# Extra PSUM banks for sequences that run alone, and reciprocal sums spread by float16 products, in a two-layer decoder

**Trace summary.** The page is one execution under the profiler, slowest core; times in us unless marked ns, Lnnn a source line. Parts: engine busy times, 40 slices in busy tenths (PEclk is TensorE's granted clock), DMA queues, the critical chain, the costliest instruction groups (busy, mean ns, idle before and its releaser), DMA issues.

```text
span 1511.1 us, 33917 instructions
## 1 busy us (share of the span) xinstructions
PE 1391.4 (92%) x13590; PEld 786.0 (52%) x13590; DVE 1287.0 (85%) x1969; ACT 1039.4 (69%) x1888; POOL 451.4 (30%) x519
## 2 busy tenths in 40 slices
PE   7888989999999999999989878999999999989997
PEld 5564555463464554554443444555555555555654
DVE  7999999989699888969797899986889898969743
ACT  3445375674856847675787689996899798979431
POOL 3433052413432513222332340341241413132310
PEclk8999999999999999999999999999999999999999
DMA  6313123201102011002310003202112020202020
GB/s 227 108 57 99 43 65 90 59 16 43 37 15 79 16 40 45 17 2 71 112 47 30 15 2 130 61 2 47 47 29 53 24 74 2 61 1 47 15 57 28
DMA packets 52940, 76.04 MB, mean 50 GB/s; under 512 B 7728, under 2 KB 22576, under 8 KB 52272
## 3 DMA queue, kind: packets, MB, share of 16 engines
q1 hardware_dynamic: 52784, 73.87, 17.1%
HBM read 38.98 MB, written 9.44 MB: 32 GB/s over the span
## 4 chain that ended last, share of the span: by engine, by line
PE 48%; DVE 32%; ACT 10%; issue 6%; POOL 2%; DMA 1%; ACTq 0%; DVEq 0%; POOLq 0%
PE bank L202 17%; PE bank L1195 5%; DVE mix_NM L1084 5%; DVE ssm_HS L1554 3%; PE bank L997 3%; PE bank L538 3%; PE bank L1221 2%; PE bank L546 2%; PE bank L526 2%; PE bank L982 2%; DVE ssm_HS L1560 2%; PE bank L561 2%; PE bank L957 1%; PE bank L499 1%; DVE attn_NM L687 1%
## 5 line engine op out<-in xcount | busy, mean ns | idle before, releaser
L1057 ACT ACTIVATE mix_P<-bank 128x512 f32<-128x512 f32 x256 | 142.4, 604 | 44.3 <-PE bank L982 43.7
L1084 DVE TENSOR_REDUCE mix_NM<-bank 128x2 f32<-128x512 f32 x256 | 162.9, 683 | 7.4 <-PE bank L957 6.9
L1313 POOL TENSOR_TENSOR ffn_room<-ffn_room 128x512 f32<-128x512 f32 x64 | 93.8, 1467 | 239.0 <-ACT ffn_room L1252 177.8
L737 POOL TENSOR_SCALAR_AFFINE_SELECT cross_P<-cross_P 128x256 f32<-128x256 f32 x128 | 89.9, 712 | 234.7 <-ACT cross_P L646 234.6
L1554 DVE TENSOR_TENSOR_SCAN ssm_HS<-ssm_DA,ssm_DD 128x1024 f32<-128x1024 f32 x64 | 150.6, 2353 | 3.1 <-ACT ssm_DD L1505 1.6
L737 POOL TENSOR_SCALAR_AFFINE_SELECT attn_P<-attn_P 128x256 f32<-128x256 f32 x128 | 85.5, 680 | 198.9 <-ACT attn_P L646 198.8
L1502 ACT ACTIVATE ssm_DA<-ssm_Z,A_T 128x255 f32<-128x255 f32 x256 | 111.7, 499 | 2.6 <-DVE ssm_HS L1554 2.1
L1925 PE MATMUL bank<-ident 128*128 128x256 bf16 x712 | 104.3, 286 | 0.5 <-DVE XR L719 0.5
L646 ACT ACTIVATE attn_P<-bank 128x384 f32<-128x384 f32 x128 | 64.0, 500 | 43.4 <-PE bank L527 43.2
L646 ACT ACTIVATE cross_P<-bank 128x384 f32<-128x384 f32 x128 | 62.5, 488 | 41.3 <-PE bank L527 41.0
L1560 DVE TENSOR_TENSOR ssm_HS<-ssm_HS,ssm_CS 128x1024 f32<-128x1024 f32 x64 | 81.7, 1276 | 1.0
(11 more groups left out here) (404 smaller groups left out, 4025.4 us busy)
## 6 DMA issues: line engine op xcount, KB each, us to landing
attn_stack<-attn_P SPq DMA_DIRECT2D x96, 128.0 KB, 2.5
cross_stack<-cross_P SPq DMA_DIRECT2D x96, 128.0 KB, 2.4
ffn_room<-f_gate SPq DMA_DIRECT2D x4, 1024.0 KB, 5.4
XR<-x SPq DMA_DIRECT2D x8, 512.0 KB, 7.1
ffn_room<-f_up SPq DMA_DIRECT2D x4, 1024.0 KB, 5.4
ffn_room<-f_down SPq DMA_DIRECT2D x4, 1024.0 KB, 5.7
x_mid<-XR SPq DMA_DIRECT2D x8, 512.0 KB, 3.0
XR<-x_mid SPq DMA_DIRECT2D x8, 512.0 KB, 3.8
```

Source lines behind the costliest of these rows:

```text
L737: nc.gpsimd.affine_select(out=diagonal, in_=diagonal, compare_op=ALU.is_ge, fill=0.0, base=0, pattern=[[0, 2], [1, P]], channel_multiplier ...
L1057: nc.scalar.activation(self.p[h % 8], bank[b4[h % 2]][:, :], ACT.Exp, scale=HD2 ** -0.5).then_inc(s["p_ready"], 1)
L1084: nc.vector.tensor_reduce(self.nm[:, t, 16 * i + 2 * g:16 * i + 2 * g + 2], bank[b4[u % 3]][:, :].rearrange("p (c k) -> p c k", c=2), AX.X ...
L1313: nc.gpsimd.tensor_tensor(self.inter[q % 2][:, 512 * (g % 2):512 * (g % 2) + 512], self.sg[g % 2], self.up[g % 2], ALU.mult).then_inc(s["i ...
```

**Timings so far.**

| | before |
|---|---|
| time, median of 3 runs | 1515.82 us (1512.69 to 1517.13) |
| the profiled execution's own time | 1512.86 us |
| its span in the profile | 1511.1 us |
| TensorE matmul busy | 1391.4 us, 92% |
| VectorE busy | 1287.0 us, 85% |
| ScalarE busy | 1039.4 us, 69% |
| GpSimd busy | 451.4 us, 30% |
| chain that ended last | PE 48%, DVE 32%, ACT 10%, issue 6%, POOL 2% |

**Reference program.**

```python
x = x + _L0_attn_ref(_layernorm(x), Wq, bq, ...)      # 16 heads of 32, causal softmax attention
x = x + _L0_xattn_ref(_layernorm(x), ctx, ctx)        # 32 heads of 16 over 8 KV heads
x = x + _L0_ffn_ref(_layernorm(x), gate, up, down)    # block-quantised gated feed-forward
x = x + _L1_attn_ref(_layernorm(x), Wx, ...)          # a scan over states
x = x + _L1_xattn_ref(_layernorm(x), ctx, ...)        # 16 heads of 32, causal cross-attention
x = x + _L1_ffn_ref(_layernorm(x), W, gate_w, A, B)   # linear layer plus the two best of 8 low-rank experts

# the attention's core, in both sublayers of 16 heads
attn = softmax(scores); out = einsum('bhqk,bhkd->bhqd', attn, v)
# the last sublayer
out  = x @ W.T
topk_w, topk_idx = top_k(softmax(x @ gate_w.T), 2)
wmat = (topk_w / sum(topk_w)) * 16                    # scattered over the 8 experts
lora = einsum('etr,eor->to', einsum('th,erh->etr', x, A) * wmat, B)
return out + lora
```

**Modification.**

1. The rows of ones that make the sums now hold 2^-12, and each sum is made twice, eight rows apart. VectorE takes the reciprocal as before, then multiplies it with a column `low_rows` and subtracts, which leaves the float16 high parts on the first rows and the remainders on the others. Eight float16 products of the whole array with a constant `spread` (filled with 2^-12) take the place of 32 strip products in float32 in each sequence. GpSimd makes the two constants at the start.
2. Sequence 0 of the first attention and the last sequence of the cross-attention write the transposed scores of their heads to three and four banks in turn in place of one.
3. The last sequence of the last sublayer has three more banks: its second transposed block has one of its own, and each of the two output sums has one. The 24 products with `f_w` are issued before the transpose of the expert weights. Its store is cut in two.
4. In the expert weights, a multiplication by 16 is folded into the next operation. Some padding buffers change size.

The strings of turns are the same.

```diff
+SUMS = 2.0 ** -12
+        spread = sb(top, "spread", [P, 2 * DC, P], F16)
+        low_rows = sb(top, "low_rows", [P, 4])
-            own(nc.gpsimd.memset(ones_of_four[:, 0, :], 1.0))
+            own(nc.gpsimd.memset(ones_of_four[:, 0, :], SUMS))
+            own(nc.gpsimd.memset(ones_of_four[:, 0, 2 * DC + 1:4 * DC], 0.0))
-                own(nc.gpsimd.memset(ones_of_four[:, i, i:i + 1], 1.0))
+                own(nc.gpsimd.memset(ones_of_four[:, i, i:i + 2 * DC + 1:2 * DC], SUMS))
+            own(nc.gpsimd.memset(spread[:], 0.0))
+            own(nc.gpsimd.memset(low_rows[:], 1.0))
+            for first, keep in ((0, -2 * DC), (2 * DC, 4 * DC - 1)):
+                own.wait()
+                own(nc.gpsimd.affine_select(out=spread[:].rearrange("p a (j d) -> p a j d", j=4), ..., fill=SUMS, base=-first,
+                                            pattern=[[-1, 2 * DC], [-32, 4], [0, 32]], channel_multiplier=1))
+                own(nc.gpsimd.affine_select(out=low_rows[:], ...))
...
+                self.low_part, self.halves = (self.rc[:, P:S].bitcast(F16)[:, P * i:P * i + P] for i in range(2))
+            def head_bank(self, n, h):
+                alone, banks = self.wide
+                return banks[h % len(banks)] if n == alone else self.b[0]
...
-                        b = self.b[0]
+                        b = self.head_bank(n, h)
...
                     pe.wait_ge(self.r_ready, n + 1)
                     banks.take(b)
                     for i in range(2 * TT):
-                        for j in range(4):
-                            at = 32 * j + 2 * TT * half + i
-                            last = nc.tensor.matmul(bank[b][32 * j:32 * j + 32, i * P:(i + 1) * P],
-                                                    ident[:, at:at + 1].broadcast_to([P, HD1]), self.rc[:, 0:P],
-                                                    start=True, stop=True)
+                        last = nc.tensor.matmul(bank[b][:, i * P:(i + 1) * P], spread[:, 2 * TT * half + i, :],
+                                                self.halves, start=True, stop=True)
...
-                nc.vector.reciprocal(self.rc[:, 0:P], bank[self.b[2]][:, 0:P]).then_inc(self.r_ready, 1)
+                own(nc.vector.reciprocal(self.rc[:, 0:P], bank[self.b[2]][:, 0:P]))
+                own.wait()
+                own(nc.vector.tensor_scalar(self.low_part, self.rc[:, 0:P], low_rows[:, 0:1], None, ALU.mult))
+                own.wait()
+                nc.vector.tensor_tensor(self.halves, self.rc[:, 0:P], self.low_part, ALU.subtract
+                                        ).then_inc(self.r_ready, 1)
...
+            def bank_of_rows(self, n, t):
+                return self.alone[0] if n == B - 1 and t else self.b
+            def bank_of_sum(self, n, t):
+                return self.alone[1 + t] if n == B - 1 else self.b
...
+                if n == B - 1:
+                    for t in range(TT):
+                        for half in range(2):
+                            yield
+                            self.pe_rows(banks, n, t, half)
                 yield
                 pe.wait_ge(s["hw_ready"], n + 1)
                 banks.take(b)
...
                 for t in range(TT):
-                    for half in range(2):
-                        yield
-                        if half == 0:
-                            banks.take(b)
-                        product(bank[b][:, :], [(xt(k, t), self.f_w.view(lambda t_: t_[:, k, :]))
-                                                for k in (2 * half, 2 * half + 1)], start=(half == 0), stop=False)
+                    if n < B - 1:
+                        for half in range(2):
+                            yield
+                            self.pe_rows(banks, n, t, half)
                     pe.wait_ge(s["hwt_ready"], n + 1)
-                    product(bank[b][:, :], [...], start=False).then_inc(s["y_ps"], 1)
+                    product(bank[self.bank_of_sum(n, t)][:, :], [...], start=False).then_inc(s["y_ps"], 1)
...
-                step(nc.vector.tensor_scalar(m2, m2, 16.0, None, ALU.mult))
-                step(nc.vector.tensor_tensor(wm, t2, wide(m2), ALU.mult))
+                step(nc.vector.scalar_tensor_tensor(wm, t2, 16.0, wide(m2), ALU.mult, ALU.mult))
...
+                wide=(0, (0, 3, 4)))                                   # first attention
+                              ..., before=attn, wide=(2 * B - 1, (4, 0, 1, 3)))   # cross-attention
+            lora = Experts(l1, 7, (3, 0, 1), row1, f_w, f_ag, f_b, first_choice)
...
+            else:                                                      # store of the last sequence
+                for t in range(TT):
+                    sp.wait_ge(lora.s["x_done"], TT * n + t + 1)
+                    sp.dma_start(out[n, t * P:(t + 1) * P, :], row1(n)[:, t, :]).then_inc(stored[(B + n) % 5], 16)
```

More of the change, by code:

```diff
@@ L240, in make_constants @@
                                         base=0, pattern=[[-1, P]], channel_multiplier=1))
+            own(nc.gpsimd.memset(spread[:], 0.0))
+            own(nc.gpsimd.memset(low_rows[:], 1.0))
+            for first, keep in ((0, -2 * DC), (2 * DC, 4 * DC - 1)):
+                own.wait()
+                own(nc.gpsimd.affine_select(out=spread[:].rearrange("p a (j d) -> p a j d", j=4),
+                                            in_=spread[:].rearrange("p a (j d) -> p a j d", j=4),
+                                            compare_op=ALU.not_equal, fill=SUMS, base=-first,
+                                            pattern=[[-1, 2 * DC], [-32, 4], [0, 32]], channel_multiplier=1))
+                own(nc.gpsimd.affine_select(out=low_rows[:], in_=low_rows[:], compare_op=ALU.is_ge, fill=0.0, base=keep,
+                                            pattern=[[32 if first else -32, 4]], channel_multiplier=-1 if first else 1))
+            for width in (2, 1):
+                own.wait()
+                own(nc.gpsimd.tensor_tensor(low_rows[:, 0:width], low_rows[:, 0:width], low_rows[:, width:2 * width], ALU.add))
             own.wait()
@@ L369, in __init__ @@
             def __init__(self, name, banks, x, wq, wk, wv, wo, buffers, bq=None, bk=None, bv=None, bo=None, context=None,
-                         context_ready=None, before=None, weights=None):
+                         context_ready=None, before=None, weights=None, wide=(0, (0,))):
                 self.b, self.x, self.context, self.context_ready = banks, x, context, context_ready
@@ L379, in __init__ @@
                 self.weights = weights
+                self.wide = wide
                 self.ql_ps = sem(f"{name}_ql_ps") if bq is not None else None
@@ L555, in pe @@
                     b = self.b[half]
+                    if n == 0 and half == 0:
+                        pe.wait_ge(done_pool, 30)
                     pe.wait_ge(self.r_ready, n + 1)
@@ L645, in act @@
                             act.wait_ge(self.pv_done, (m - 8) // 4 + 1)
-                        nc.scalar.activation(self.p[h % 8][:, :], bank[self.b[0]][:, 0:S + P], ACT.Exp,
+                        nc.scalar.activation(self.p[h % 8][:, :], bank[self.head_bank(n, h)][:, 0:S + P], ACT.Exp,
                                              scale=HD1 ** -0.5).then_inc(self.p_ready, 1)
@@ L691, in dve @@
                 dve.wait_ge(self.pv_done, DC * n + DC)
-                nc.vector.reciprocal(self.rc[:, 0:P], bank[self.b[2]][:, 0:P]).then_inc(self.r_ready, 1)
+                if n == 0:
+                    dve.wait_ge(done_pool, 30)
+                own(nc.vector.reciprocal(self.rc[:, 0:P], bank[self.b[2]][:, 0:P]))
+                own.wait()
+                own(nc.vector.tensor_scalar(self.low_part, self.rc[:, 0:P], low_rows[:, 0:1], None, ALU.mult))
+                own.wait()
+                nc.vector.tensor_tensor(self.halves, self.rc[:, 0:P], self.low_part, ALU.subtract
+                                        ).then_inc(self.r_ready, 1)
                 for half in range(2):
@@ L880, in __init__ @@
                 self.nm = sb(st, "mix_NM", [P, TT, 32])
-                self.nq = sb(st, "mix_NQ", [32, 2, S], F16)[:, 0, :]
+                self.nq = sb(st, "mix_NQ", [32, S], F16)[:, :]
                 self.rs = sb(st, "mix_RS", [P, TT, 8])
@@ L1602, in build, with __init__ @@
         class Experts:
-            def __init__(self, st, b, x, f_w, f_ag, f_b, first_choice):
-                self.b, self.x = b, x
+            def __init__(self, st, b, alone, x, f_w, f_ag, f_b, first_choice):
+                self.b, self.alone, self.x = b, alone, x
                 self.f_w, self.f_ag, self.f_b, self.first_choice = f_w, f_ag, f_b, first_choice
@@ L1625, in pe @@
                     pe.wait_ge(self.norm.xn_ready, TT * n + t + 1)
-                    banks.take(b)
+                    rb = self.bank_of_rows(n, t)
+                    banks.take(rb)
                     for c in range(DC):
```

(61 more changed lines are left out.)

**Estimate beforehand.** TensorE was taken to bound most of the span (busy 92%, 48% of the chain). Spreading 11 us, cross-attention banks 2 us and last sublayer 4 us sum to 17 us, rounded to 16: 1500 us, between 1491 and 1509.

**Outcome.** About level: a run takes 0.18% less time than it did.

| | before | after |
|---|---|---|
| time, median of 20 runs | 1516.8 us (1512.69 to 1520.34) | 1513.7 us (1510.27 to 1518.56) |
| ratio after / before | | 0.9982 (0.9973 to 0.9990) |
| the profiled execution's own time | 1512.86 us | 1513.78 us |
| span in the profile | 1511.1 us | 1512.1 us |

The change makes the kernel 2.7 us faster (1.5 to 4.1 us, the ratio on 1516.8 us); 1500 us was predicted, between 1491 and 1509. The profiled execution of before was 3.9 us quicker than its kernel's median, that of after was at its own. A position that stands later in the second trace is therefore partly the luck of the first one, and the worth of a change is taken from the timed runs.

The account below looks back on a forecast made before the run.

Parts of the forecast that it names:

- Shorter spreading products save 1.35 us of TensorE in each sequence: Spreading of reciprocals: eight float16 products take 0.53 us where 32 float32 strips take 1.88 us, 1.35 us less a sequence.
- Eleven of the twenty microseconds saved by shorter products reach the end: Spreading over sixteen sequences: net of VectorE's added operations, 11 us of a possible 20 us counted as gain.
- the products stand on the chain of waits: Spreading products: their 32 strips, 1.88 us a sequence, were said to stand on the chain that TensorE holds for 48%.
- Two operations on VectorE cost 0.45 us where the sequence waits, nothing where TensorE has other work, and where VectorE is full no more than the gain: Between reciprocal and products: 0.45 us added; net gain 0.9 us where waiting, 1.35 us with other TensorE work, near nothing where VectorE is full.
- strongest way to a slower time: Added VectorE operations delay its following turns, TensorE's saving falls into waits: 0.5 us a sequence and more, 1522 us; slower: chance 0.03.
- The end gains 6 us: 4 in the last sublayer and the store, 2 in the cross-attention's heads: Last sequences: more banks save 2 us in cross-attention heads; moved products, second transposed block and split store save 4 us.
- the moved products would run past the wait that they fill: Last sublayer: 24 products behind 20 idle ones take 5.2 us, overshooting the expert-weight wait by about 3.5 us.
- Extra banks for the first sequence bring nothing: First sequence of the first attention: no gain from extra banks, since VectorE is full with weight quantisation there.

**Why the forecast was too large by 13 us.**

The forecast was 1500 us, 16 us less than before; the change took 2.7 us off. The main cause of the measured outcome: the two halves of the change work against each other. The extra banks, the reordered products and the split store for the last sequences, run alone, take 7.0 us off (5.0 to 8.9). The float16 spreading, run alone, adds 1.1 us (1.7 less to 3.8 more) where it was to take 11 us off. The sum would be 5.9 us less; 2.7 us less was measured (1.5 to 4.1). The three intervals allow for that gap. Whether the two parts also interact stays open; the granted clock, below, differs by enough to make such a gap.

**Shorter spreading products save 1.35 us of TensorE in each sequence.** Right as a size: the 32 float32 strip products of a sequence took 1.88 us, the eight float16 ones take some 0.61 us.

**Eleven of the twenty microseconds saved by shorter products reach the end.** This is the step that failed: with its two VectorE operations paid for, the spreading was to take 11 us off, and alone it took none off (1.1 us more). That the products stand on the chain of waits was right, and not at one sequence alone: in the trace of before they hold it for 22.9 us, in 13 of 16 sequences. What was wrong was to take time on that chain for time that can be gained, with a discount by feel. When a link gets shorter, another wait that ended a little earlier takes its place. With float16 strips in place of float32 ones, and nothing else changed, the products' time on the chain fell to 1.6 us and the kernel was only 6.8 us faster (4.1 to 9.6). What reads the products is VectorE's multiplication, and in the trace of before VectorE stood idle for them for 6.8 us in all 32 multiplications, because it waits mostly for the first half of the products and often has work of other sequences in between. That number could have been read beforehand. That it equals the measured gain is in part luck: the interval is wide, and 1.3 us of the idle time stayed. That it is a ceiling is not shown, since TensorE's own later work also comes earlier.

**Two operations on VectorE cost 0.45 us where the sequence waits, nothing where TensorE has other work, and where VectorE is full no more than the gain.** Too small, and charged in the wrong place. They take 0.286 and 0.292 us, and the products are released 1.61 us after the reciprocal starts in place of 0.96 us. With both operations taken out of the float16 spreading (so that the remainders are left out and each reciprocal counts twice), the kernel was 6.1 us faster, 0.38 us a sequence, about two thirds of the operations' own length: nearly all that the shorter products gain. VectorE is busy 86% of the changed kernel, and its reciprocals and the operations behind them hold the chain for 15.3 us in place of 2.9 us. The prediction had named this loss as its strongest way to a slower time and gave a slower time a chance of 0.03. The Trainium skill, "VectorE: DVE Perf Modes", section on the TRN2 errata, has a formula for a float32 tensor_tensor, (N + 151) / 0.96 ns, from which an estimate for 128 columns is 0.291 us; the trace agrees with 0.292 us for the subtraction, which reads float32 and writes float16.

**The constants were left out of the sum.** GpSimd spends some 4.5 us more at the start, and its memsets then collide with VectorE. With the constants made and never read the kernel took 1.4 us more (0.2 less to 3.0 more), so a loss is likely but not shown, and a VectorE operation of 64 columns took 1.76 us in place of 0.19 us. The Trainium skill, "SBUF — State Buffer", section "Who interferes with whom", says that VectorE and GpSimd share a pair of ports, that VectorE's tensor_scalar can take that pair, and that the one that issues first keeps it for its whole instruction. The trace agrees: the tensor_scalar was held back while a memset of 3.75 us for two ran beside it, and the 2048-column tensor_tensor beside the same memsets kept its 2.29 us. By that page a tensor_tensor with both inputs in SBUF meets only a GpSimd instruction that reads SBUF; 2.29 us in both kernels agrees.

The account can be checked at one place. 6.8 us less from shorter products and 1.4 us more for the constants give 5.4 us less for the float16 spreading without its two VectorE operations; 5.0 us less was measured (2.7 to 7.3). The 6.1 us of the two operations are the difference of two measurements and check nothing by themselves, and with intervals this wide a part of the fit is luck.

**The end gains 6 us: 4 in the last sublayer and the store, 2 in the cross-attention's heads.** Right in the sum: the banks alone measured 7.0 us. For the heads, the time from the last sequence's first scores to its reciprocal is 19.8 us in both kernels with the extra banks and 20.9 to 21.3 us in the five without, all at full clock: 1.1 to 1.5 us in place of 2. The last sequence's stretch in the last sublayer went from 20.97 to 16.53 us and the store from 4.4 to 3.7 us, so 5.1 us in place of 4. About 1 us of that is the clock: with the spreading alone the clock happened not to fall in that wait, and the stretch took 19.9 us without the extra banks, so that the order and the banks by themselves are worth 3.4 us there. That the moved products would run past the wait that they fill, because the idle products stand ahead of them, came about: by 3.9 us, from 1500.95 us, right behind the expert weights, to 1504.85 us, where 3.5 us was forecast. Whether another order could gain that time was not tried.

**Extra banks for the first sequence bring nothing.** Two pairs of kernels differ by the banks. The first reciprocal starts at 83.8 us both before and with the banks alone, which agrees. With the float16 spreading it starts at 86.5 us without the banks and at 85.1 us with them; whether that 1.4 us is the banks' was not tried.

**The granted clock** was not part of the sum, and stays open as a part of the cause. Its mean over a run was 0.977 in the 20 runs of the changed kernel (0.974 to 0.980), 0.980 in those of before, 0.980 with the banks alone, 0.979 with the spreading alone and 0.984 with the float16 strips. Among runs of one kernel, those with the lower clock are longer: the changed kernel took 1510.3 us at 0.980 and 1518.6 us at 0.974, and within each of the seven kernels 0.001 less goes with 0.5 to 1.5 us more. By that estimate 0.003 is worth some 1.5 to 4.5 us: as much as the gap between 5.9 and 2.7 us above, and a good part of what the float16 strips gained. Whether the change lowers the clock or both follow from something else was not tried. The traces show one place. In the window from 150 to 165 us the clock was 1.00 in the profiled run of before, 0.66 in that of after and 0.92 with the banks alone. These lines are that window before, after and with the banks alone (window, TensorE, weight loads, VectorE, ScalarE and GpSimd busy, clock, DMA share, GB/s):

```profile
150.00:165.00 15.00, 12.88 (x166) 6.89 (x159) 13.51 (x25) 4.30 (x7) 2.35 (x1) 1.00 0.01 3
```

```profile
150.00:165.00 15.00, 11.81 (x84) 5.24 (x85) 10.96 (x21) 3.12 (x6) 3.76 (x2) 0.66 0.01 2
```

```profile
150.00:165.00 15.00, 13.22 (x161) 7.05 (x154) 12.25 (x22) 3.40 (x6) 2.35 (x1) 0.92 0.01 2
```

With the banks alone the first reciprocal starts at 83.8 us as before and the second at 152.4 us in place of 151.1 us, so a fall of the clock near 149 us goes with a loss of 1.3 us there. A level of 0.66 is a mean of the two levels, 2.4 and 1.2 GHz; how much of it the slower release of the spreading products causes wasn't tried.

**What to carry to other kernels.**

Time on the chain of waits is not time that can be gained: here 22.9 us of chain gave 6.8 us, since other waits ended just behind. The idle time of what reads the result, over the whole span, came much closer (6.8 us). Work that is moved to an engine that is nearly full is paid for also where no wait is seen, here about two thirds of its length. An idle stretch of TensorE can cost twice, by itself and by the clock behind it: 15 products took 4.23 us behind one and 3.43 us at full clock. Constants made at the start belong in the sum when the maker shares something with the engine that is busiest there.

**What was not expected of the hardware.**

Eight products of the whole array and 32 products of four strips take the same time in float16: in the first sequence eight took 0.61 us from first to last, and the 32 ended 0.63 us after the first began, against 1.95 us for the 32 in float32. The saving came from the type, not from the use of the whole array; so the doubled sums, the split and the new constants were needed for precision only.

GpSimd and VectorE also met further on, in kernels where nothing of that stage had changed except its timing. These are VectorE and GpSimd in the kernel with the spreading alone:

```profile
433.76 2.86 DVE L1190 TENSOR_TENSOR ffn_room<-ffn_room,ffn_e 128x1024 bf16<-128x1024 bf16 x1
```

```profile
433.72 2.35 POOL L755 TENSOR_TENSOR XR<-XR,l_bo 128x1024 f32<-128x1024 f32 x1 [3.45 <-ACT attn_XN L378]
```

The operation of 1024 bf16 columns, 0.69 us as a rule, took 2.86 us when a GpSimd addition had started 0.04 us ahead of it. The kernel with the whole change has the same meeting (2.87 us at 432.9 us), the kernel before has not. Moving work by some microseconds can make or undo such a meeting of 2.2 us.
